# Expert rows gathered through an inverted slot list and added to node rows in DRAM

### What is the reference?

```python
def _L1_mix_ref(...):
    k = _layer_norm(k, ln_k_g, ln_k_b)
    v = _layer_norm(v, ln_v_g, ln_v_b)
    kv = jnp.einsum('bhsd,bhse->bhde', k, v) / S
...
def _L1_ffn_ref(x, gamma, beta, Wr, br, W1, b1, W2, b2):
    xn = (x - mu) * jax.lax.rsqrt(var + EPS) * gamma + beta
    logits = jnp.einsum('bsd,de->bse', xn, Wr) + br
    top_vals, top_idx = jax.lax.top_k(logits, K)          # K = 2 of 8 experts
    w = jax.nn.softmax(top_vals, axis=-1)
...
    for e in range(E):
        h = jax.nn.gelu(jnp.einsum('bsd,dh->bsh', xn, W1[e]) + b1[e], approximate=False)
        y_e = jnp.einsum('bsh,hd->bsd', h, W2[e]) + b2[e]
        y = y + y_e * w_full[..., e, None]
...
x = x + _L1_ffn_ref(_layernorm(x), ...)
```

### Which lines change?

The scatter, the DRAM tensors of the slots and their zero fill, and the return stage go. The router's stage stores the normalised rows to DRAM (`expert_rows`, 264 columns: 256 channels and the 8 gates), stores the nodes' rows to a second tensor (`sum_dram`), and then loads the expert weights. The placing stage stores the gates behind their rows. A new stage inverts the slot list on VectorE and TensorE with one-hot matrices: for each slot, which node it holds. The multiply stage gathers the rows of each slot tile with an indirect DMA three tiles ahead, multiplies the biased result by the gate, and adds it to `sum_dram` with an accumulating indirect DMA, each waiting for the one before. At the end one DMA copies `sum_dram` to the output. In the attention sums, keys and values get a column of ones, so that four matmuls a tile are left of six. Cut to its core:

```diff
                 def tail(t, u, rows):
                     ready(sp, s_x, t)
                     sp.dma_start(tile_rows(k.x_dram, t), at(k.x, t)).then_inc(s_kept, 16)
...
+            pe.wait_ge(self.s_one, 1)
             stop = rows == LAST
             for a in range(KC):
-                keys, values = kv[0:rows, a * P:(a + 1) * P], kv[0:rows, C + a * P:C + (a + 1) * P]
-                nc.tensor.matmul(product[:, a * P:(a + 1) * P], values, keys, start=False, stop=stop, skip_group_check=True)
-                nc.tensor.matmul(product[:, C + a:C + a + 1], values, k.ones[0:rows, 0:1], start=False, stop=stop, skip_group_check=True)
-                last = nc.tensor.matmul(product[:, C + KC + a:C + KC + a + 1], keys, k.ones[0:rows, 0:1], start=False, stop=stop, skip_group_check=True)
+                nc.tensor.matmul(product[:, a * (P + 1):(a + 1) * (P + 1)], kv[0:rows, KC + a, 0:P], kv[0:rows, a, :], start=False, stop=stop, skip_group_check=True)
+            for a in range(KC):
+                sums = product[:, KC * (P + 1) + a:KC * (P + 1) + a + 1]
+                last = nc.tensor.matmul(sums, kv[0:rows, a, 0:P], k.ones[0:rows, 0:1], start=False, stop=stop, skip_group_check=True)
...
+                for u in range(2):
+                    sp.sem_inc(s_kept[u], 16)
+                sp.dma_start(k.sum_dram[0:PADDED, :].rearrange("(t p) c -> p t c", p=P), k.x[:, :, :]).then_inc(s_x, 16)
 
...
-                    ready(pool, s_xn, t)
-                    nc.gpsimd.tensor_copy(at(k.rows, t), xn[u][:, :]).then_inc(s_kept, 1)
-
-                pipelined(pool, head, no_tail)
+                    ready(sp, s_xn, t)
+                    rows = k.expert_rows[t * P:(t + 1) * P, 0:C] if isinstance(t, int) else k.expert_rows[bass.ds(t * P, P), 0:C]
+                    sp.dma_start(rows, xn[u][:, :]).then_inc(s_kept[u], 16)
+
+                pipelined(sp, head, no_tail)
+                sp.wait_ge(s_kept[0], 16 + 16 * (TILES // 2 + 1))
+                sp.wait_ge(s_kept[1], 16 + 16 * (TILES // 2))
+                sp.wait_ge(s_x, 16)
+                load_expert_weights(nc, sp, k)
 
             @block.vector
             def _(dve):
...
+                sp.wait_ge(s_g, 1)
+                sp.dma_start(k.expert_rows[:, C:ROW].rearrange("(t p) e -> p t e", p=P), gates[:, :, :]).then_inc(s_stored, 16)
+                sp.wait_ge(s_stored, 16)
+
...
+    for e in range(EXPERTS):
+        sp.dma_start(k.w1[:, e], k.ins["L1_ffn_W1"][e].rearrange("(k p) n -> p k n", p=P)).then_inc(k.s_weights, 16)
+        sp.dma_start(k.b1[:, e], k.ins["L1_ffn_b1"][e].partition_broadcast(P)).then_inc(k.s_weights, 16)
+        sp.dma_start(k.w2[:, e], k.ins["L1_ffn_W2"][e].rearrange("(k p) n -> p k n", p=P)).then_inc(k.s_weights, 16)
+    sp.dma_start(k.b2.rearrange("p e n -> p (e n)"), k.ins["L1_ffn_b2"].rearrange("e n -> (e n)").partition_broadcast(P)).then_inc(k.s_weights, 16)
+
...
+                whole = dict(allow_small_or_imprecise_dtypes=True)
+                nc.gpsimd.iota(tile_id, pattern=[[1, T], [0, PAIRS]], base=0, channel_multiplier=0, **whole).then_inc(s_const, 1)
...
+                nc.vector.tensor_scalar(part[:, 1, :], slots, 7, None, ALU.arith_shift_right).then_inc(s_part, 1)
+                dve.wait_ge(s_part, 2)
+                nc.vector.tensor_copy(split, part).then_inc(s_split, 1)
+                dve.wait_ge(s_split, 1)
+                dve.wait_ge(s_const, 5)
+                for r in range(ROUNDS):
+                    u = r % 2
+                    mine = slice(r * PAIRS, (r + 1) * PAIRS)
+                    over = lambda ap: ap[:, mine].unsqueeze(1).to_broadcast([P, T, PAIRS])
+                    if r > 0:
+                        dve.wait_ge(s_ready, r)
+                    nc.vector.tensor_tensor(hot, tile_id, over(split[:, 1, :]), ALU.is_equal).then_inc(s_hot, 1)
+                    if r > 1:
+                        dve.wait_ge(s_used, r - 1)
+                    nc.vector.tensor_tensor(low[u], lane_id.unsqueeze(1).to_broadcast([P, PAIRS, P]),
+                                            split[:, 0, mine].unsqueeze(2).to_broadcast([P, PAIRS, P]), ALU.is_equal).then_inc(s_low, 1)
+                    dve.wait_ge(s_hot, r + 1)
+                    nc.vector.tensor_tensor(by_tile[u], hot, over(tiles), ALU.mult)
+                    nc.vector.tensor_scalar(by_lane[u], hot, lane[:, 0:1], None, ALU.mult).then_inc(s_ready, 1)
+                dve.wait_ge(s_sum, 1)
+                nc.vector.tensor_copy(nodes_in, sums[0:T, 0:P]).then_inc(s_copied, 1)
+                dve.wait_ge(s_turned, 1)
+                nc.vector.tensor_scalar(number, turned[:, 0:T], -1.0, None, ALU.add).then_inc(s_step, 1)
+                nc.vector.tensor_scalar(other, turned[:, 0:T], 0.0, lane[:, 1:2], ALU.is_equal, ALU.mult).then_inc(s_step, 1)
+                dve.wait_ge(s_step, 2)
+                nc.vector.tensor_scalar(k.gather_from[:, :], number, 0.0, None, ALU.max).then_inc(s_step, 1)
+                nc.vector.tensor_tensor(k.add_to[:, :], number, other, ALU.add).then_inc(s_step, 1)
+
+            @block.tensor
+            def _(pe):
+                for r in range(ROUNDS):
+                    u = r % 2
+                    pe.wait_ge(s_ready, r + 1)
+                    for m in range(PAIRS):
+                        for hots in (by_tile[u], by_lane[u]):
+                            first, end = r == 0 and m == 0 and hots is by_tile[u], r == ROUNDS - 1 and m == PAIRS - 1 and hots is by_lane[u]
+                            last = nc.tensor.matmul(sums[0:T, 0:P], hots[:, :, m], low[u][:, m, :], start=first, stop=end)
+                    last.then_inc(s_sum if r == ROUNDS - 1 else s_used, 1)
+                pe.wait_ge(s_copied, 1)
+                nc.tensor.transpose(turned[:, 0:T], nodes_in, k.ident[0:T, 0:T]).then_inc(s_turned, 1)
+
...
             def _(sp):
-                sp.dma_start(b2.rearrange("p e n -> p (e n)"), k.ins["L1_ffn_b2"].rearrange("e n -> (e n)").partition_broadcast(P)).then_inc(s_b2, 16)
-                with sp.Fori(0, SLOT_TILES // 2) as i:
-                    for u in range(2):
-                        t = 2 * i + u
-                        free(sp, s_turned, t)
-                        sp.dma_start(rows[u], slots(k.expert_in, t)).then_inc(s_rows[u], 16)
+                sp.wait_ge(k.s_sum, 16 * SLOT_TILES)
+                sp.dma_start(k.out, k.sum_dram[0:NODES, :]).then_inc(s_out, 16)
+                sp.wait_ge(s_out, 16)
 
             @block.gpsimd
             def _(pool):
-                start_at_two(pool, s_done)
-                with pool.Fori(0, SLOT_TILES // 2) as i:
-                    for u in range(2):
-                        ready(pool, s_y, 2 * i + u)
-                        carry(pool, k)
-                        nc.gpsimd.dma_start(slots(k.expert_out, 2 * i + u), y[u]).then_inc(k.s_stored[u], 16)
-                        pool.wait_ge(k.s_stored[u], 16 * i + 16)
-                        pool.sem_inc(s_done, 1)
+                def gather(t):
+                    nc.gpsimd.indirect_dma_start(out=rows[t % B], out_offset=None, in_=k.expert_rows,
+                                                 in_offset=bass.IndirectOffsetOnAxis(ap=k.gather_from[:, t:t + 1], axis=0)).then_inc(k.s_taken[t % B], 16)
+
+                for t in range(B - 1):
+                    gather(t)
+                for t in range(SLOT_TILES):
+                    if t + B - 1 < SLOT_TILES:
+                        gather(t + B - 1)
+                    ready(pool, s_y, t)
+
+                    if t > 0:
+                        pool.wait_ge(k.s_sum, 16 * t)
+                    nc.gpsimd.indirect_dma_start(out=k.sum_dram, out_offset=bass.IndirectOffsetOnAxis(ap=k.add_to[:, t:t + 1], axis=0),
+                                                 in_=y[t % 2], in_offset=None, compute_op=ALU.add).then_inc(k.s_sum, 16)
 
...
+                    u = b % 2
                     e = dve.snap(which[u], min_val=0, max_val=EXPERTS - 1)
                     ready(dve, s_down, t)
-                    free(dve, s_done, t)
-                    nc.vector.tensor_tensor(y[u], down[u][:, 0:C], b2[:, bass.ds(e, 1), :].rearrange("p a n -> p (a n)"), ALU.add).then_inc(s_y, 1)
-
-                interleaved(dve, SLOT_TILES, nothing, add_bias, copy_hidden, finish)
+                    nc.vector.tensor_tensor(biased[u], down[u][:, 0:C], b2[:, bass.ds(e, 1), :].rearrange("p a n -> p (a n)"), ALU.add).then_inc(s_biased, 1)
+                    ready(dve, s_biased, t)
+
+                    if not isinstance(t, int) or t > 1:
+                        dve.wait_ge(k.s_sum, 16 * t - 16)
+                    nc.vector.tensor_scalar(y[u], biased[u], rows[b][:, bass.ds(C + e, 1)], None, ALU.mult).then_inc(s_y, 1)
+
...
-    k.expert_out = nc.dram_tensor("expert_out", [SLOT_TILES * P, C], F32).ap()
+    k.expert_rows = nc.dram_tensor("expert_rows", [PADDED, ROW], F32).ap()
+    k.sum_dram = nc.dram_tensor("summed_rows", [PADDED + P, C], F32).ap()
```

(185 more changed lines are left out.)

117 lines of the change are left out of this document (19 added, 98 removed).

### What did one profiled run look like?

One profiled execution on the slowest core, in us unless ns is written; L12 is line 12 of the kernel. 1 busy time (PEld: TensorE's weight loads), 2 busy tenths in 40 slices (PEclk: granted clock), 3 DMA queues, 4 the chain that ended last, 5 costly groups with the idle time before them and its releaser, 6 DMA issues. The chain is left out here.

```text
span 6638.1 us, 97989 instructions
## 1 busy us (share of the span) xinstructions
PE 5657.1 (85%) x27663; PEld 4094.6 (62%) x27664; DVE 2936.1 (44%) x7556; ACT 1176.5 (18%) x2518; POOL 2980.5 (45%) x3087
## 2 busy tenths in 40 slices
PE   7589999999876879999999999679999996508990
PEld 7457777777644757777777777356666664405660
DVE  8644444444476555554545453421111212713332
ACT  0132222121221221212111111400000002302220
POOL 0036666666410235444444444066677762151115
PEclk9999999999997989999999999789999998559995
DMA  1123333333300433333333333155555654031113
GB/s 62 50 89 103 104 101 106 103 103 102 113 5 10 162 123 112 122 107 125 106 126 106 126 104 119 57 172 177 185 183 176 188 176 145 2 141 59 58 56 118
DMA packets 393706, 726.30 MB, mean 109 GB/s; under 512 B 126999, under 2 KB 276481, under 8 KB 390058
## 3 DMA queue, kind: packets, MB, share of 16 engines
q0 software_dynamic: 138912, 379.51, 19.6%
q1 hardware_dynamic: 240618, 333.19, 15.0%
q10 hardware_dynamic: 14112, 12.85, 0.6%
HBM read 543.00 MB, written 182.27 MB: 109 GB/s over the span
## 5 line engine op out<-in xcount | busy, mean ns | idle before, releaser
L505 POOL DMA_INDIRECT e_rows<-table,e_edge x2592 | 2590.5, 999 | 2020.2 <-issue 958.7
L728 PE MATMUL e_dense<-wide,x 128*120 128x256 f32 x7938 | 1780.6, 381 | 0.0
L728 PEld LDWEIGHTS e_dense<-wide,x 128*120 128x120 f32 x7938 | 1433.2, 183 | 283.2 <-issue 45.0
L559 PE MATMUL e_total<-e_rows,e_hot 128*64 128x256 f32 x5184 | 1226.0, 391 | 98.6 <-DMA e_rows<-table,e_edge 93.6
L559 PEld LDWEIGHTS e_total<-e_rows,e_hot 128*64 128x64 f32 x5184 | 700.4, 140 | 558.1 <-issue 136.1
L538 DVE TENSOR_TENSOR wide<-wide,e_total 128x128 f32 x324 | 93.7, 289 | 1982.6 <-PE e_total L567 1941.0
L748 PE MATMUL e_bank<-x,e_heavy 104*128 104x490 bf16 (+4 forms) x2592 | 527.0, 304 | 0.0
L673 DVE TENSOR_SCALAR x<-code_id,e_code 104x490 bf16<-104x490 bf16 x1728 | 515.2, 371 | 0.0
L697 ACT ACTIVATE x<-e_bank 128x490 f32<-128x490 f32 x648 | 367.4, 589 | 493.7 <-PE e_bank L748 492.3
L748 PE MATMUL e_bank<-x 104*128 104x490 bf16 (+2 forms) x1296 | 389.8, 309 | 42.6 <-DVE e_heavy L678 42.5
L546 ACT ACTIVATE e_by_node<-e_total 64x256 f32<-64x256 f32 x324 | 122.3, 377 | 1597.3 <-PE e_total L559 1473.1
(11 more groups left out here) (389 smaller groups left out, 6187.2 us busy)
## 6 DMA issues: line engine op xcount, KB each, us to landing
adjacency_blocks<-x SPq DMA_DIRECT2D x27, 2940.0 KB, 9.3
x<-adjacency_blocks SPq DMA_DIRECT2D x81, 720.0 KB, 4.4
e_rows<-table,e_edge POOLq DMA_INDIRECT x2592
x<-adjacency_blocks SPq DMA_DIRECT2D x27, 780.0 KB, 4.3
table<-wide SPq DMA_DIRECT2D x147, 128.0 KB, 1.7
expert_in<-zero_wide SPq DMA_DIRECT2D x1, 13568.0 KB, 39.0
wide<-expert_in SPq DMA_DIRECT2D x106, 128.0 KB, 2.0
expert_out<-wide POOLq DMA_DIRECT2D x106, 128.0 KB, 2.0
```

The lines of the kernel that those rows point to most:

```text
L505: nc.gpsimd.indirect_dma_start(out=self.rows[:, j, m, :], out_offset=None, in_=k.table, in_offset=bass.IndirectOffsetOnAxis(ap=self.edge[b ...
L559: last = self.nc.tensor.matmul(self.total[j][0:WINDOW, 0:C], self.hot[:, j, m, :], self.rows[:, j, m, :], start=(m == 0), stop=(m == SUB - 1))
L728: product = self.nc.tensor.matmul(self.out[0:VIRTUAL, 0:C], self.block[:, t, :], self.k.rows[:, t, :], start=(t == 0), stop=(t == TILES - 1))
```

### How fast was the old version?

| | us |
|---|---|
| time, median of 3 runs | 6638.45 |
| lowest and highest | 6629.39 to 6640.15 |
| the profiled execution's own time | 6639.84 |
| its span in the trace | 6638.1 |
| PE busy (share of the span) | 5657.1 (85%) |
| DVE busy | 2936.1 (44%) |
| POOL busy | 2980.5 (45%) |
| DMA, mean over the span | 109 GB/s |

### What was predicted before the run?

The program was taken as a chain of stages, so what a stage loses comes off the end. Terms of -20, -30, +15 and -130 us gave about -165 us: 6470 us, between 6395 and 6580.

### What happened to the run time?

Faster: a run takes 2.8% less time than it did.

| | before | after |
|---|---|---|
| time, median, us | 6639.3 (4 runs) | 6451.29 (4 runs) |
| lowest and highest, us | 6629.39 to 6645.83 | 6433.79 to 6455.95 |
| span of the profiled execution, us | 6638.1 | 6454.1 |

The ratio is 0.9715, with a 95% interval from 0.9704 to 0.9727: 188 us less, where 165 us less had been forecast.

A forecast was written before the change was run, and what follows sets the result against it.

The forecast's parts named there:

- The way back: End of the kernel: the 146 us return stage gives way to one DRAM copy of 25 us with its ends, 130 us less.
- The additions in DRAM: Multiply stage: each addition lands in 3 to 4 us, about at TensorE's pace, 15 us more in all.
- Ahead of the expert matmuls: From the router to the first slot tile: scatter and its wait go, stores and inversion come, net about 30 us less.
- scatter and wait: From the first scatter to the first slot tile's load VectorE and TensorE do nothing: 134 us go.
- a store of all rows: Router's store of all rows, 6.4 MB at 395 GB/s: about 16 us, holding up its first tiles.
- a wait for the gates' store: Gates' store of many small pieces, queued behind the weights: about 30 us past the placing stage, an estimate.
- the inversion: New stage before the multiply stage: seven rounds of four VectorE operations, likelier 7 us a round, about 55 us with its tail.
- The two matmuls a tile dropped from the attention sums: Attention sums, TensorE busy nearly without a gap: two of six matmuls a tile go, about 20 us less.
- 98 passes of 0.21 us: Attention sums: 98 dropped matmuls, each with a weight load and a pass of about 0.21 us.
- The zero fill: Zero fill of the slots' DRAM tensors: was hidden, so removing it gains nothing.

### Why was the prediction right, and where its terms were off?

The prediction was right: 6470 us between 6395 and 6580 was forecast, 6451.29 us measured. The main cause is the one with the largest term. The return stage (98 gathers issued one after the other, gating, adding, storing, with TensorE idle) is gone from the end; its work now runs under the matmuls of the experts as 106 additions in DRAM, and one copy of 6.4 MB is left. That took 129.1 us off the stretch behind the last matmul, of 188 us in all. Its mechanism was forecast; in smaller terms luck had a part, as said below.

- **The way back, forecast 130 us less.** In the traces the stretch from the last expert matmul to the end went from 162.1 to 33.0 us, 129.1 less. With the return stage put back alone the kernel took 6574.12 us, 122.8 us more, and that stretch 161.3 us. Of the 33.0 us the last copy takes 23.2, and 24.6 from its issue to the end; 25 with its ends had been forecast.

- **The additions in DRAM, forecast 3 to 4 us each and 15 us in all.** One lands in 3.8 us, and the next starts some 0.8 us later: 4.6 to 4.7 us a slot tile, just over TensorE's 4.5. The multiply stage took 498.2 us, 7.3 more than before. With a plain write in place of the addition, every wait kept, a write landed in 2.4 us and the stage took 484.7 us, so the additions cost 13.5 us. Without them the stage was 6.2 us shorter than in the kernel before, which was not forecast; TensorE's wait for ScalarE in it fell from 22.2 to 10.8 us, and no run took that apart. The additions cost so little since they are hidden: from the first one's start to the last one's it is 489 us, three times the return stage they replace. The Trainium skill's page "DMA: Bandwidth & Descriptors", in "Rules for kernel authors", says that an accumulating DMA reads its destination and writes it later, and that the earlier DMA's semaphore must be waited for. By that rule the chain cannot be broken while two slot tiles may hold the same node; no run here took the wait away. Slots are sorted by expert and a node's two experts differ, so only slot tiles of different experts can share a node; the wait between tiles of one expert looks removable, which was not tried.

- **Ahead of the expert matmuls, forecast 30 us less; it was 47.** The sum had 134 us of scatter and wait going, and about 101 us coming: a store of all rows, a wait for the gates' store, and the inversion. The router and the stretch from placing to the first slot tile went from 86.0 and 176.9 us to 127.4 and 88.6. The step that failed is the wait for the gates' store, put at 30 us behind the weight loads without a row to show it: that store landed in 6.1 us, inside the placing stage. No data moved in the 5 us before it was issued, so it did not queue behind loads still under way, and the price of that stays open. What the step missed is that a stage closes only when its queue engine has issued everything: the 25 weight loads stood at the end of the router's stage, their issues lengthened from 0.4 us to as much as 1.6, and the placing stage began 27.3 us after the router's last turn. With the same loads issued from the inversion's stage it began after 2.6 us, and the kernel took 6431.25 us, 20 less. So two errors of about 25 to 30 us cancelled, and that is luck. The stores of rows held up the router by 14.2 us (16 forecast). From the inversion's first step to the first gather it was 51 us (55 forecast), but not for the reason given: VectorE's four operations took 4.5 us in each of the seven rounds where 7 had been forecast, and TensorE, with 37.8 us of matmuls at a granted clock of 0.50, set the pace from 5880 us on, which the sum did not have. That this term came near is luck as well.

- **The two matmuls a tile dropped from the attention sums, forecast 20 us less; net 11 to 14.** This term was mis-sized, since it let the whole saving count. The group of matmuls of the first tile went from 1.36 us (2439.88 to 2441.24) to 0.92 (2442.06 to 2442.98), and 49 tiles make 21.6 us saved on TensorE. The forecast had 98 passes of 0.21 us; the trace counts 196, two to a matmul, and they overlap, so its 20 us came near what TensorE saved by luck. But TensorE's wait for VectorE's one-hot matrices in the same stage rose from 16.7 to 27.6 us. With the six matmuls put back alone that wait was 16.7 us again and the kernel took 6465.19 us, 13.9 us more. The 15.3 us less up to the router's first turn hold 6.6 us of the second edge sums and convolution too (1420.6 before, 1414.0 after), which the change does not touch.

- **The zero fill, forecast as hidden.** TensorE's second update of layer 0 ran for 106 us in both traces (2160.2 to 2266.4 and 2162.8 to 2268.7), so taking the fill away gained nothing there.

What stays open: the scatter was not put back on the chip, so the 88.3 us between placing and the first slot tile are read from the two traces alone. The parts of the program that the change does not touch differ from one execution to the next: the second edge sums and convolution took from 1411.2 to 1429.0 us in the six traces.

### What carries over to other kernels?

A stage that only moves rows at the end of a program is worth its whole length if its work fits under a stage that another engine bounds, even where the new form is several times dearer: compare one step of the new chain, issue and landing, with the pace of the stage that is to hide it. Before you queue transfers for later, look at what closes the stage that they are issued from: the issues themselves can hold it open. And a saving on an engine that is nearly full counts only until the next engine that feeds it becomes the wait.

### What did the runs show of the hardware?

An addition in DRAM by an indirect DMA of 128 rows of 1 KB holds GpSimd for 1.59 us and lands in 3.8 us; a plain indirect write of the same rows took 0.99 us and 2.4 us.

The inversion was lighter on VectorE than the 692 ns for 512 float columns of the kernel before had led to expect. Groups of lines after (busy, mean ns):

```profile
L2835 PE MATMUL iv_sums<-wide 128*106 128x128 bf16 x196 | 37.8, 397 | 27.5 <-DVE wide L2817 27.5
...
L2813 DVE TENSOR_TENSOR wide<-wide 128x1792 bf16<-128x1792 bf16 x7 | 14.2, 2023 | 4.5 <-PE iv_sums L2835 4.5
...
L2810 DVE TENSOR_TENSOR wide<-wide 128x1484 bf16<-128x1484 bf16 x7 | 6.5, 932 | 1.0 <-POOL wide L2794 0.8
...
L2798 DVE TENSOR_SCALAR wide<-slot 128x98 int32<-128x98 int32 x1 | 3.9, 3872 | 2.3 <-PEq L213 2.3
L2790 POOL IOTA wide<- 128x1484 bf16 x1 | 3.8, 3833 | 34.0 <-ACTq L2786 34.0
```

Both bf16 operations compare two tensors, but the first, which repeats one value along the innermost direction, took 1.13 ns a column and the second, whose innermost step is 1, took 0.63. The Trainium skill's page "VectorE: DVE Perf Modes", in "What auto-detection actually checks", says that a two-source operation takes its faster mode if every tensor is 16-bit with step 1 or -1; the trace agrees, with 0.63 against 1.13 ns. TensorE was the one to be full in the inversion: 30.00 us busy in 5880 to 5910 us, at a granted clock of 0.50, the lower level of 1.2 GHz, after a placing stage with 3 us of matmuls in 36.

An operation on 98 integer columns took 3.87 us beside an iota on GpSimd, which started 0.02 us before it and ended 0.06 us before it. That looks like VectorE being held until GpSimd was done; it was not tried.
